# The last image of a mixture-of-experts kernel: rows scattered to token places, and a new order in the tail

### What is the reference?

```python
x = x + conv(_gn(x))                       # deformable convolution, 8 groups
t = _to_tokens(x)
t = t + attn(_ln_t(t))                     # 32 slices per head, softmax over slices
t = t + ffn(_ln_t(t))

def ffn(x):                                # B, S, D = 4, 1024, 128
    xt = x.reshape(N, D)
    logits = xt @ Wr + br
    top_p, top_idx = jax.lax.top_k(softmax(logits), 2)
    weights = top_p / top_p.sum(axis=-1, keepdims=True)
    xn = (xt - mean(xt)) * rsqrt(var(xt) + 1e-5)
    xe = xn[None] * ln_g[:, None] + ln_b[:, None]          # 8 experts
    h = gelu(einsum('end,edh->enh', xe, W1) + b1)          # hidden width 512
    y = einsum('enh,ehd->end', h, W2) + b2
    return (weights[:, :, None] * chosen_two(y, top_idx)).sum(axis=1)
```

### What was edited?

It consists of three parts, all in the tail.

1. The last image's rows are sorted into a DRAM tensor of their own, 129 numbers wide: the last is the row's token number (choice and token, plus one). The tiles of this image are then not stored in expert order and picked. Instead each tile, once copied out of PSUM, is scattered by one indirect DMA to the places of its tokens in `token_rows`; a row of padding goes to a place behind the tokens. Two direct loads bring the rows of the first and the second choice back for the adds. The places are found by VectorE from the loaded numbers.
2. The late tiles stand in other slots: eight ahead of the last image's ranks and fifteen behind, and tiles 8 to 22 go through eight weight buffers, of which four are those of the last image. Their loads are issued in another order, and VectorE's copies into the last image's buffers wait for the last late tile.
3. In the last image, ScalarE takes its second exponential right after the first, and VectorE normalises the rows (`normalise2`) after the gates rather than ahead of them; ScalarE makes a second copy of the normalised rows.

```diff
+ACT_LAST = {**ACT_STEPS, 20: ("exp1",), 19: ("logits3", "exp0"), 21: ("e0",)}
+DVE_LAST = {**DVE_STEPS, 38: (), 41: ("normalise2",)}
-LATE_SPLIT = 13
-LATE_TILE_SLOTS = tuple(SLOTS + (2 + 38 * i // LATE_SPLIT if i < LATE_SPLIT else 43 + 5 * (i - LATE_SPLIT) // 4)
-                        for i in range(ROWS + 1))
+LATE_WIDE = 8
+LATE_LOADS = {1: (4,), 2: (5,), 3: (6,), 4: (7, 8, 9, 10, 11), 7: (12, 13), **{i: (i + 6,) for i in range(8, ROWS - 6)}}
+LATE_TILE_SLOTS = tuple(SLOTS + at for at in (2, 9, 10, 11, 16, 25, 26, 33) + tuple(range(40, 40 + ROWS + 1 - 8)))
+LATE_GELU_SLOTS = tuple(SLOTS + at for at in (2, 9, 10, 11, 23, 25, 28, 35) + tuple(range(40, 40 + ROWS + 1 - 8)))
-TAIL_WEIGHT_SLOT = 57
+TAIL_WEIGHT_SLOT = 59
...
+        last_dram = nc.dram_tensor("last_rows", [ROWS * P, C + 1], F32, kind="Internal").ap()
+        token_dram = nc.dram_tensor("token_rows", [TOP * N + ROWS * P, C], F32, kind="Internal").ap()
...
         def ring_part(b, i, w):
-            return ring[:, i % RING, w, :] if b < B - 1 else tail_ring[i % RING][:, w, :]
+            if b == B - 1:
+                return tail_ring[i % RING][:, w, :]
+            if b == LATE and i >= LATE_WIDE:
+                place = late_place(i)
+                return tail_ring[place][:, w, :] if place < RING else ring[:, place - RING, w, :]
+            return ring[:, i % RING, w, :]
...
+                sp.dma_start(last_dram.rearrange("(i p) c -> p i c", p=P),
+                             zeros[:, :].rearrange("p (o c) -> p o c", o=1).broadcast_to([P, ROWS, C + 1]))\
+                  .then_inc(s.last_zeroed, 16)
...
+            def load_choices():
+
+                sp.wait_ge(s.rows_scattered, 16 * ROWS)
+                sp.wait_ge(s.rows_added, TOP * NT * (B - 1))
+                for c in range(TOP):
+                    sp.dma_start(picked[:, c * NT:(c + 1) * NT, :],
+                                 token_dram.rearrange("(m p) c -> p m c", p=P)[:, c * NT:(c + 1) * NT, :])\
+                      .then_inc(choices_loaded[c], 16)
...
-                if i >= RING:
+                if b == LATE and i >= LATE_WIDE:
+                    if late_place(i) < RING:
+                        sp.wait_ge(s.projected, IMAGES_GROUPS)
+                    if i >= LATE_WIDE + RING:
+                        sp.wait_ge(s.expert_summed, ROWS * b + i - 2 * RING + 1)
+                elif i >= RING:
                     sp.wait_ge(s.expert_summed, ROWS * b + i - RING + 1)
...
-                pl.indirect_dma_start(sorted_dram,
+                pl.indirect_dma_start(sorted_dram if b < B - 1 else last_dram,
                                       bass.IndirectOffsetOnAxis(ap=row_no[:, b % 2, m:m + 1], axis=0),
-                                      xn_tok[:, t, :], None).then_inc(s.rows_sorted, 16)
+                                      xn_tok[:, t, :] if b < B - 1 else last_xn[:, m, :], None)\
+                  .then_inc(s.rows_sorted, 16)
...
+            def scatter_rows(i):
+
+                if i in CHUNKS[0:3]:
+                    pl.wait_ge(s.places_found, CHUNKS.index(i) + 1)
+                pl.wait_ge(s.expert_copied, ROWS * (B - 1) + i + 1)
+                pl.indirect_dma_start(token_dram,
+                                      bass.IndirectOffsetOnAxis(ap=place_no[:, i:i + 1], axis=0),
+                                      last_rows[:, i, 0:C], None).then_inc(s.rows_scattered, 16)
...
-                    for m in share_of(at, pick_slot(b_), PICK_SLOTS, TOP * NT):
-                        pick_rows(b_, m)
+                    if b_ == B - 1:
+                        for i in tile_of(b_, at):
+                            if i:
+                                scatter_rows(i - 1)
+                    else:
+                        for m in share_of(at, pick_slot(b_), PICK_SLOTS, TOP * NT):
+                            pick_rows(b_, m)
...
+                elif step == "xn":
+                    if b == B - 1:
+                        act.wait_ge(s.xn_ready, b + 1)
+                        act.activation(last_xn[:, NT:2 * NT, 0:C], last_xn[:, 0:NT, 0:C], ACT.Copy)\
+                           .then_inc(s.xn_copied, 1)
...
+            def find_homes(q):
+
+                tiles = slice(CHUNKS[q], CHUNKS[q + 1])
+                number = last_rows[:, tiles, C]
+                dve.wait_ge(tiles_loaded[q], 16 * B)
+                dve.wait_ge(s.tokens_numbered, 1)
+                chain(s.place_chain, dve.scalar_tensor_tensor(
+                    place_f[:, tiles], number, 0.0, unowned[:, TOP * NT:TOP * NT + ROWS][:, tiles],
+                    ALU.is_equal, ALU.mult), q + 1)
+                dve.scalar_tensor_tensor(place_no[:, tiles], number, -1.0, place_f[:, tiles], ALU.add, ALU.add)\
+                   .then_inc(s.places_found, 1)
...
             def copy_weights(i):
                 if i == 0:
                     dve.wait_ge(s.experts_resident, 16 * 2 * E)
                     dve.wait_ge(s.tiles_ready, B)
+                    dve.wait_ge(s.expert_summed, ROWS * (B - 1))
```

More of the change, by code:

```diff
@@ L79 @@
              21: ("e0", "exp1"), 23: ("e1",), 25: ("sums",), 27: ("M",),
-             31: ("std1",), 35: ("xt",), 36: ("std2",), 38: ("exp",), 44: ("gateT",)}
+             31: ("std1",), 35: ("xt",), 36: ("std2",), 38: ("exp",), 42: ("xn",), 44: ("gateT",)}
 DVE_STEPS = {3: ("stats",), 6: ("normalise",), 8: ("bout",), 11: ("temps",), 12: ("recip0",), 14: ("recip1",),
@@ L123 @@
 tiles_loaded_0 tiles_loaded_1 tiles_loaded_2 tiles_turned tiles_scaled
-ring_0 ring_1 ring_2 ring_3 experts_resident tail_weights_copied
+ring_0 ring_1 ring_2 ring_3 wide_0 wide_1 wide_2 wide_3 experts_resident tail_weights_copied
 hidden_summed hidden_ready expert_summed expert_copied expert_stored rows_picked rows_added image_stored
+number_chain tokens_numbered place_chain places_found last_zeroed xn_copied rows_scattered choices_loaded_0 choices_loaded_1
 """
@@ L153, in tile_slots, with gelu_of @@
     return LATE_TILE_SLOTS if b == LATE else TILE_SLOTS
+def gelu_of(b, slot):
+    slots = LATE_GELU_SLOTS if b == LATE else TILE_SLOTS
+    return [i for i in range(ROWS) if slots[i] == slot]
 def tile_of(b, slot):
@@ L205, in conv_attn_moe @@
         values_loaded = (s.values_even, s.values_odd)
+        choices_loaded = (s.choices_loaded_0, s.choices_loaded_1)
         rows_dram = nc.dram_tensor("set_rows", [B, P, G * KINDS * SETS], F32, kind="Internal").ap()
@@ L251, in conv_attn_moe @@
         count = sb("count", [P, GRID])
-        zeros = sb("zeros", [P, P])
+        zeros = sb("zeros", [P, C + 1])
         ones = sb("ones", [P, P])
@@ L342, in conv_attn_moe @@
         assert at[0] <= REGION - ROWS * C
-        last_rows = x_flat[:, 0:ROWS * C].rearrange("p (i c) -> p i c", i=ROWS)
-        last_xsT = x_flat[:, ROWS * C:ROWS * (C + P)].rearrange("p (i n) -> p i n", i=ROWS)
+        last_rows = x_flat[:, 0:ROWS * (C + 1)].rearrange("p (i c) -> p i c", i=ROWS)
+        last_xsT = x_flat[:, ROWS * (C + 1):ROWS * (C + 1 + P)].rearrange("p (i n) -> p i n", i=ROWS)
+        last_xn = y_flat[:, 2 * N:2 * N + TOP * NT * (C + 1)].rearrange("p (m c) -> p m c", c=C + 1)
+        numbers = y_flat[:, 2 * N + TOP * NT * (C + 1):2 * N + TOP * NT * (C + 1) + 4 * (TOP * NT + ROWS)]            .rearrange("p (w n) -> p w n", w=4)
+        counted, unowned, place_f = numbers[:, 0, :].bitcast(I32), numbers[:, 1, :], numbers[:, 2, 0:ROWS]
+        place_no = numbers[:, 3, 0:ROWS].bitcast(U32)
         resident = asb[:, :, :, :].rearrange("p x i n -> p (x i n)")[:, 0:E * 2 * HID]\
@@ L352, in rows_of_tile, with normal_row @@
         def rows_of_tile(b, i):
-            return rows_in[:, i, :] if b < B - 1 else last_rows[:, i, :]
+            return rows_in[:, i, :] if b < B - 1 else last_rows[:, i, 0:C]
+        def normal_row(b, t):
+            return xn_tok[:, t, :] if b < B - 1 else last_xn[:, t, 0:C]
         def row_chunk(b, q):
@@ L434, in expert_bank, with late_place, ring_done @@
             return 7 if b < B - 1 else 4 + i % 2
-        def ring_of(b, i):
-            r = i % RING
-            return r, b * len(range(r, ROWS, RING)) + i // RING + 1
+        ring_loaded = (s.ring_0, s.ring_1, s.ring_2, s.ring_3)
+        wide_loaded = (s.wide_0, s.wide_1, s.wide_2, s.wide_3)
+        def late_place(i):
+            return (i - LATE_WIDE) % (2 * RING)
         def ring_part(b, i, w):
-            return ring[:, i % RING, w, :] if b < B - 1 else tail_ring[i % RING][:, w, :]
-        ring_loaded = (s.ring_0, s.ring_1, s.ring_2, s.ring_3)
+            if b == B - 1:
[4 more added lines that the diff above has]
+            return ring[:, i % RING, w, :]
+        def ring_done(b, i):
+            if b == LATE and i >= LATE_WIDE:
+                place, use = late_place(i), (i - LATE_WIDE) // (2 * RING)
+                if place < RING:
+                    return wide_loaded[place], use + 1
+                r = place - RING
```

(79 more changed lines are left out.)

### What does the profiler show before the change?

The page is one execution under the profiler, slowest core; times in us unless marked ns, Lnnn a source line. Parts: engine busy times, 40 slices in busy tenths (PEclk is TensorE's granted clock), DMA queues, the critical chain, the costliest instruction groups (busy, mean ns, idle before and its releaser), DMA issues.

```text
span 1324.2 us, 50754 instructions
## 1 busy us (share of the span) xinstructions
PE 995.3 (75%) x22310; PEld 810.4 (61%) x22310; DVE 827.8 (63%) x1645; ACT 776.6 (59%) x1433; POOL 676.9 (51%) x642
## 2 busy tenths in 40 slices
PE   4586776867887758998887768988787667768790
PEld 3465654656566546886576557874576556557790
DVE  5766757586757845557579656565768565435361
ACT  2776665766677553667657545765665634354360
POOL 2664545564645584336845764438545854003324
PEclk9688897988798888999988868997987889897995
DMA  6402120222000312652110323732112120623512
GB/s 162 108 24 56 66 56 18 76 47 72 24 24 24 91 50 70 168 174 81 47 39 25 105 83 87 198 107 54 37 38 81 53 73 15 180 84 115 179 51 77
DMA packets 140459, 103.23 MB, mean 78 GB/s; under 512 B 43537, under 2 KB 123730, under 8 KB 139730
## 3 DMA queue, kind: packets, MB, share of 16 engines
q1 hardware_dynamic: 136146, 91.61, 24.8%
q0 software_dynamic: 4096, 8.40, 2.2%
HBM read 76.31 MB, written 23.66 MB: 75 GB/s over the span
## 4 chain that ended last, share of the span: by engine, by line
PE 48%; DVE 17%; ACT 15%; issue 9%; POOL 8%; DMA 2%; SPq 0%; DVEq 0%; POOLq 0%; ACTq 0%
PE ps L918 12%; PE ps L902 9%; PE ps L1133 7%; PE ps L1145 5%; ACT xsb L1281 5%; PE ps L926 5%; DVE asb L1617 4%; POOL ysb L776 3%; POOL picked L747 2%; DVE xsb L1594 2%; DVE ysb L1608 2%; DVE region L1844 2%; ACT asb L1299 2%; PE ps L858 2%; POOL sorted_rows L737 2%
## 5 line engine op out<-in xcount | busy, mean ns | idle before, releaser
L776 POOL TENSOR_TENSOR ysb<-ysb,rw 128x576 f32<-128x576 f32 x300 | 336.7, 1144 | 342.5 <-DVE ysb L1608 342.2
L902 PE MATMUL ps<-xsb,ysb 64*64 64x96 f32 x11008 | 329.7, 271 | 119.7 <-issue 28.4
L902 PEld LDWEIGHTS ps<-xsb,ysb 64*64 64x64 f32 x11008 | 280.8, 150 | 179.6 <-issue 97.5
L1281 ACT ACTIVATE xsb<-xsb,pick 128x576 f32<-128x576 f32 (+1 forms) x480 | 336.8, 751 | 5.2
L1617 DVE COPY asb<-ps 128x960 f32<-128x960 f32 (+1 forms) x208 | 215.6, 1043 | 118.1 <-PE ps L918 108.5
L765 POOL TENSOR_TENSOR ysb<-rw,count 128x576 f32<-128x576 f32 (+1 forms) x150 | 175.8, 1172 | 73.4 <-PE ps L902 72.7
L918 PE MATMUL ps<-asb,vd 32*32 32x258 f32 x8192 | 186.1, 395 | 25.4 <-issue 14.9
L1290 ACT ACTIVATE osp<-ps 128x258 f32<-128x258 f32 x128 | 43.0, 443 | 244.4 <-PE ps L918 244.4
L918 PEld LDWEIGHTS ps<-asb,vd 32*32 32x32 f32 x8192 | 125.5, 104 | 75.6 <-issue 43.9
L1365 ACT ACTIVATE region<-ps,b_col 128x128 f32<-128x128 f32 x368 | 105.3, 370 | 95.6 <-PE ps L1133 95.4
L1594 DVE TENSOR_TENSOR xsb<-rw,ps 128x576 f32<-128x576 f32 (+1 forms) x150 | 108.0, 720 | 58.3 <-PE ps L902 57.3
(11 more groups left out here) (291 smaller groups left out, 1150.1 us busy)
## 6 DMA issues: line engine op xcount, KB each, us to landing
ring<-in_L_ffn_W SPq DMA_DIRECT2D x138, 256.0 KB, 3.3
vd<-group_values SPq DMA_DIRECT2D x128, 128.0 KB, 2.7
set_rows<-ring SPq DMA_DIRECT2D x4, 1376.0 KB, 6.6
rw<-set_rows SPq DMA_DIRECT2D x30, 172.0 KB, 3.3
group_values<-region SPq DMA_DIRECT2D x32, 128.0 KB, 3.5
asb<-in_L_ffn_W SPq DMA_DIRECT2D x16, 256.0 KB, 5.5
region<-sorted_rows SPq DMA_DIRECT2D x6, 512.0 KB, 4.6
expert_rows<-region SPq DMA_DIRECT2D x6, 512.0 KB, 5.0
```

The costliest lines, as they stand in the source:

```text
L776: pl.tensor_tensor(ysb[:, ch % DEPTH, 0:sets, u, :], ysb[:, ch % DEPTH, 0:sets, NU - 1, :], rows_of(ig)[:, 2 + u, first:first + sets].rear ...
L902: last = pe.matmul(ps[64 * j:64 * j + 64, bank + i, NV * GRID * q:NV * GRID * (q + 1)], ysb[rows, ch % DEPTH, col, :, :].rearrange("p u y ...
L1281: act.activation(xsb[:, ch % DEPTH, 0:sets, v, :], xsb[:, ch % DEPTH, 0:sets, NV - 1, :], ACT.Relu, bias=pick[:, v:v + 1], scale=-1.0).the ...
```

### How fast was the old version?

| | before |
|---|---|
| time, median of 3 runs | 1333.26 us (1326.91 to 1343.31) |
| profiled execution: time, span | 1326.63 us, 1324.2 us |
| mean granted clock of TensorE, share of full speed | 0.878 |
| busy share of PE / VectorE / ScalarE / GpSimd | 75% / 63% / 59% / 51% |
| chain that ended last: PE / VectorE / ScalarE / issue / GpSimd / DMA | 48% / 17% / 15% / 9% / 8% / 2% |
| 1120 to 1160 us: PE busy | 28.80 of 40 us |
| 1220 to 1240 us: PE busy, DMA busy share | 15.86 of 20 us, 0.93 |
| 1240 to 1290 us: PE busy, DMA busy share | 46.17 of 50 us, 0.23 |
| 1290 to 1325 us: PE busy, GpSimd busy | 1.16 and 15.11 of 35 us |

### What was expected?

One serial chain was taken to set the last 200 us: last image's attention, sort, 23 expert tiles, collection of rows. Terms 13 - 2 + 13 = 24 us off the span gave 1309 us, range 1297 to 1321.

### What happened to the run time?

New time over old: 0.9842, so faster.

| | before | changed |
|---|---|---|
| median | 1330.48 us (4 runs) | 1306.88 us (1302.3 to 1311.18, 4 runs) |
| ratio to before | | 0.9842, 95% interval 0.9807 to 0.9877 |
| the same two programs compared again, beside the experiments | 1326.17 us (25 runs) | 1310.18 us (10 runs), 0.9903, interval 0.9866 to 0.9939 |
| profiled execution, span | 1324.2 us | 1309.4 us |
| tail: from VectorE's add of the last convolution group to the end of the span | 197.8 us | 181.0 us |

The change is faster by 1 to 1.6%, inside 2%.

A forecast was written before the change was run, and what follows sets the result against it.

The forecast's parts named there:

- the likeliest outcome: Whole kernel: time within 2% of before, chance 0.54, against 0.43 for faster and 0.03 for slower by over 2%.
- The predicted sum: Whole span: 13 from late tiles, minus 2 for weight copies, plus 13 at the end, 24 us off.
- The sort of the last image 18 us earlier: Last image's attention: five tiles fewer, both exponentials together, second normalisation behind the gates; sort about 18 us earlier, near 1193.
- Late tiles end 13 us earlier: After the ranks: fifteen late tiles at 2.45 us each end near 1231, so 13 of the 18 us arrive.
- Weight copies that wait for the last late tile, 2 us: Before the last image's tiles: weight copies wait for the last late tile, costing 2 us.
- The end gains 13 us: After the tiles: scatters overlap them, GpSimd issues 39 x 1.25 = 49 us, end near 1300; gain 13 us.
- The strongest way to slower: Sort, tiles and scatters: 516-byte rows take twice the time in a filled DMA system, ending at 1345; slower by over 2%, 0.03.

The follow-up runs named there:

- the scatter in the old order: Changed kernel with late tiles, exponentials, normalisation, buffer ring and weight copies as in the kernel before, keeping the scatter: 1318.37 us, ratio 0.9944.
- the new order alone: Changed kernel without the scatter: last image's rows stored in expert order and picked as before; tile order, exponentials, normalisation, eight buffers kept: 1320.59 us, ratio 0.9947.

### Why was the prediction right in its time, and which of its terms were off?

The main cause of the measured outcome: the last image's rows are collected while its expert tiles run, not after them, and the new order lets GpSimd's queue of indirect DMAs start 12.7 us earlier in the tail (110.1 us against 122.8 with the scatter in the old order). The tail is counted from VectorE's last convolution add to the end. It fell from 197.8 to 181.0 us. With the new order alone it was 191.9 us, with the scatter alone 191.0 us. After the last tile there is one scatter, two direct loads, the adds and the store, 15.9 us, where 32.9 us stood before.

The predicted time, 1309 us with a range of 1297 to 1321, lay near the measured median of 1306.88 us, and the direction and the likeliest outcome (within 2%) came out. The predicted sum was 24 us. The first comparison of medians gives 23.6 us, the second 16.0, and the traces, stage by stage, 16.8. So the sum is about 7 us too large against what the stages show. That the time came so near is luck in part: the 24 us were taken off 1333.26 us, the median of 3 runs, which lies 7.1 us above the 1326.17 us of the 25 later runs. The 7 us are 1.6 in the late tiles, 1.1 in the weight copies and 4.5 in the end. Term by term:

- The sort of the last image 18 us earlier: it came 15.0 us earlier (84.4 to 69.4 us in the tail). The mechanism was right: fewer late tiles in the attention, one table load for both exponentials, the second normalisation behind the gates. TensorE's clock was left out of it. Before, TensorE stood idle 3.15 us, then ran 16 matmuls of a late tile, the transposes and the router's 16 matmuls, which took 2.16 us at a granted clock of 0.88. In the changed kernel no tile stands there: the transposes come right behind 3.03 us of idle time, the router's matmuls behind another 1.11 us, and they took 3.58 us at 0.50, the level of 1.2 GHz. In all six profiled executions with the new order they took 3.49 to 3.58 us, with the scatter in the old order 2.00.
- Late tiles end 13 us earlier: 11.4. The pace of 2.45 us was exact.
- Weight copies that wait for the last late tile, 2 us: 3.1 us (turn to first tile 5.78 against 2.70).
- The end gains 13 us, with GpSimd's 39 indirect DMAs in 49 us: this is the term that failed. The tiles and the end together gained 8.5 us: tiles 43.8 to 52.4 us, end 32.9 to 15.9. The 39 DMAs took 57.3 us, from 1238.47 to 1295.76, 8.3 us more than forecast, and they started 2.0 us later in the tail than forecast; what follows them took 13.6 us where 16.3 were allowed, which took 2.7 back. They were priced at 0.95 + 0.30 us, a price of stretches in which VectorE makes no wide copy. Beside one they take up to 1.51 us; with the weight copies cut from 1024 to 32 elements a partition they returned to 0.96 and 0.97 on average and were 5.9 us shorter together. The rest of the gap is 2.39 us in which GpSimd stood at the first scatter while picks that could have gone stood behind it. The first part could have been read from the kernel before: its 16 late picks ran beside the same wide copies and took 0.94 to 1.39 us, 1.05 on average, as these rows of its timeline show:

```profile
1255.38 0.69 DVE L1860 COPY osp<-asb 128x1024 f32 x1 [0.44 <-issue]
1255.50 1.39 POOL L747 DMA_INDIRECT picked<-expert_rows,row_no  x1 [0.30 <-issue]
1257.17 0.75 DVE L1860 COPY osp<-asb 128x1024 f32 x1 [0.45 <-issue]
1257.19 0.94 POOL L747 DMA_INDIRECT picked<-expert_rows,row_no  x1 [0.30 <-issue]
```

- Not foreseen at all: the late image's picks, now spread among scatters, came so late that VectorE's adds stalled 6.82 us and TensorE 5.05. The stall did stretch the tiles, but not the end: with the adds six slots later it was gone and the last tile was copied 5 us earlier, yet the time did not fall (ratio 0.9905 against 0.9903, tail 183.1 against 181.3 us). Taking the 16 picks off GpSimd made the tail 173.4 us. So GpSimd's queue was the limit, as predicted, and the stall only a place where its lateness shows.
- The strongest way to slower, longer rows of 516 bytes that fill the DMA system and bring 1345 us, did not happen: the 16 sorts were issued 19.3 us from first to last (1197.78 to 1217.09), as before (19.2); the first two loads of the sorted rows took 4.8 us (median) where they took 6.6, the third 6.4 where it took 8.0; and the first turn waited for the last late tile's copy, not for the rows.

On the copies, the Trainium skill, "SBUF — State Buffer", section "SBUF: two separate sides", says of DMAs issued from GpSimd that beside an fp32 SBUF-to-SBUF copy on VectorE, GpSimd "is locked out of the shared port pair and **cannot write the descriptors**". By that rule, the trace agrees as far as durations go: 1.45 us beside a copy of 0.69 us, 0.96 us beside one of 0.18. That the descriptors are what waits, no run here shows.

### What carries over to other kernels?

When indirect DMAs move from behind a loop into it, count every one that its issuing queue holds in that stretch, those of other images too, and price them in a stretch where VectorE does what it will do beside them. A stall on two engines may be only where a third engine's lateness shows: move the waiting step, and see whether the end moves. And compare stages from a common mark when the part before the mark varies by more than the change.

### What did the runs show of the hardware?

- A wide VectorE copy (128 x 1024, float32, 0.69 us) beside a GpSimd indirect DMA stretches the latter from 0.95 to as much as 1.51 us, but not each time: in the kernel before, a DMA that started 0.02 us behind such a copy took 0.94 us, and the copy 0.75. In the changed kernel single copies took 0.79 and 0.80 us.
- Eight matmuls of a tile took 1.06 us in a run of tiles and 2.05 us right after TensorE had been idle 5.05 us (1278.29). The windows of the changed kernel (stretch, length, busy time of PE, of its weight loads PEld, of DVE, ACT and POOL, granted clock, DMA share, GB/s) show the clock at 0.50, the level of 1.2 GHz, in the router's matmuls and behind the stall, and at 1.00, 2.4 GHz, from 1283 us on:

```profile
1183.50:1187.10 3.60, 3.59 (x17) 3.59 (x18) 0.35 (x6) 2.85 (x3) 0.00 (x0) 0.50 0.00 0
1278.00:1282.00 4.00, 3.71 (x17) 3.74 (x18) 3.70 (x13) 0.00 (x0) 3.08 (x3) 0.50 0.15 51
1283.00:1292.00 9.00, 8.96 (x81) 8.77 (x79) 4.96 (x16) 5.68 (x21) 7.15 (x7) 1.00 0.14 46
```

- The same convolution ended 27 us apart in profiled executions (add at 1114.67 us with a granted clock of 0.90 from 100 to 1100 us, at 1141.71 us with 0.87). These two ran on different chips; on one and the same chip the adds lay 16.4 us apart (1125.36 and 1141.71). That is as much as the change moves, and the likely reason why two comparisons of the same programs gave 0.9842 and 0.9903; no run isolates it.
